# Moving row normalisation to VectorE, re-ordering the last attention step and the padding writes, and adding unread fp32 products on TensorE

**Profiler page.** The page is one execution under the profiler, slowest core; times in us unless marked ns, Lnnn a source line. Parts: engine busy times, 40 slices in busy tenths (PEclk is TensorE's granted clock), DMA queues, the critical chain, the costliest instruction groups (busy, mean ns, idle before and its releaser), DMA issues.

```text
span 332.9 us, 6880 instructions
## 1 busy us (share of the span) xinstructions
PE 262.9 (79%) x2020; PEld 209.3 (63%) x2020; DVE 182.9 (55%) x545; ACT 169.8 (51%) x402; POOL 144.7 (43%) x268
## 2 busy tenths in 40 slices
PE   0666889998998998898989773467989699999700
PEld 0453656676666776676667441247989699999700
DVE  6168857877768787768887792023631111111225
ACT  2223556876777666866786654224333233333423
POOL 4320203532544154648642667321577744444500
PEclk9996799999999999999999998565999799999955
DMA  4981011110111001111110105102477666676066
GB/s 117 297 239 32 2 36 37 32 27 16 29 34 35 13 22 35 44 32 46 49 33 19 52 18 174 50 8 79 146 201 201 200 200 188 186 189 180 16 186 194
DMA packets 40790, 30.76 MB, mean 92 GB/s; under 512 B 5157, under 2 KB 34603, under 8 KB 40754
## 3 DMA queue, kind: packets, MB, share of 16 engines
q1 hardware_dynamic: 38482, 26.11, 29.7%
q0 software_dynamic: 2272, 4.22, 3.6%
HBM read 19.60 MB, written 6.71 MB: 79 GB/s over the span
## 4 chain that ended last, share of the span: by engine, by line
PE 48%; DVE 13%; DMA 9%; issue 7%; POOL 6%; SPq 6%; ACT 4%; POOLq 0%; DVEq 0%
PE p_mix L821 11%; DVE nmax L1070 5%; PE p_max L618 5%; PE p_v L642 5%; DMA k_p<-k_t 5%; PE p_v L832 5%; PE p_b L832 5%; SPq L346 4%; PE p_x L587 3%; PE p_mix L631 3%; POOL slots L511 3%; PE p_b L660 2%; DMA ctx_sb<-results 2%; PE p_k L594 1%; ACT on_t L917 1%
## 5 line engine op out<-in xcount | busy, mean ns | idle before, releaser
L1070 DVE TENSOR_REDUCE nmax<-p_max 128x4 f32<-128x512 f32 x128 | 85.3, 681 | 12.2 <-PE p_max L618 11.5
L904 ACT ACTIVATE prob<-p_mix 128x512 f32<-128x512 f32 x128 | 72.6, 596 | 19.5 <-PE p_mix L631 18.3
L618 PE MATMUL p_max<-k_p,u_t 128*128 128x512 f32 x128 | 53.6, 444 | 8.4 <-DMA k_p<-k_t 6.2
L631 PE MATMUL p_mix<-u_t,k_p 128*128 128x256 f32 x256 | 57.1, 314 | 2.2 <-DMA u_t<-nmax_t 1.6
L557 POOL DMA_INDIRECT results<-ys,dest x39 | 38.0, 974 | 37.0 <-DVE dest L1346 30.3
L631 PEld LDWEIGHTS p_mix<-u_t,k_p 128*128 128x128 f32 x256 | 41.4, 193 | 13.6 <-ACT prob L904 7.2
L992 ACT ACTIVATE hid_t<-p_mix 128x512 f32<-128x512 f32 x39 | 23.3, 597 | 52.2 <-PE p_mix L821 52.2
L821 PE MATMUL p_mix<-xs_t,w 128*128 128x128 f32 x312 | 46.2, 294 | 2.8 <-ACT xs_t L986 2.8
L821 PEld LDWEIGHTS p_mix<-xs_t,w 128*128 128x128 f32 x312 | 40.3, 202 | 5.1 <-issue 3.1
L511 POOL DMA_INDIRECT slots<-rows_x,slot x32 | 32.0, 1000 | 9.2 <-issue 7.5
L642 PE MATMUL p_v<-prob,v_pad 128*32 128x256 f32 x512 | 35.1, 393 | 0.0
(11 more groups left out here) (174 smaller groups left out, 435.0 us busy)
## 6 DMA issues: line engine op xcount, KB each, us to landing
w<-in_L_ffn_w1s_dram SPq DMA_DIRECT2D x39, 256.0 KB
k_p<-k_t SPq DMA_DIRECT2D x64, 64.0 KB
xs<-slots SPq DMA_DIRECT2D x39, 64.5 KB, 2.7
w_all<-in_L_ffn_w2s_dram SPq DMA_DIRECT2D x8, 256.0 KB, 5.3
x_sb<-results SPq DMA_DIRECT2D x4, 256.0 KB, 4.1
ctx_sb<-results SPq DMA_DIRECT2D x4, 256.0 KB, 5.2
out_dram<-y_sb SPq DMA_DIRECT2D x4, 256.0 KB, 2.7
x_sb<-in_x_dram SPq DMA_DIRECT2D x1, 768.0 KB
```

Of the source, the lines that this page charges most:

```text
L618: nc.tensor.matmul(p_max[k % 2][:, :], u_t[u][:, g, t, :], k_p[u][:, g, :, :].rearrange("p q s -> p (q s)"), start=True, stop=True).then_i ...
L631: m = nc.tensor.matmul(p_mix[h % 2][:, 256 * k:256 * k + 256], k_p[u][:, h // 2, HALF * (h % 2) + k, :], u_t[u][:, h // 2, :, :].rearrange ...
L904: nc.scalar.activation(prob[:, h // 2, HALF * (h % 2):HALF * (h % 2) + HALF, :].rearrange("p k n -> p (k n)"), p_mix[h % 2][:, :], ACT.Exp ...
L1070: nc.vector.tensor_reduce(nmax[:, :, k % G, k // G], p_max[k % 2][:, :].rearrange("p (n s) -> p n s", s=S), AX.X, ALU.max, negate=True).th ...
```

**Old kernel.**

- median of 3 runs: 334.94 us (334.38 to 335.51)
- the profiled execution's own time: 334.86 us
- its span in the profile: 332.9 us
- PE busy: 262.9 us, 79%
- DVE busy: 182.9 us, 55%
- ACT busy: 169.8 us, 51%
- POOL busy: 144.7 us, 43%
- mean granted clock of TensorE: 0.92

**Task.**

```python
x = x + xattn(layernorm(x), ctx, ctx, wq1, wk1, wq2, wk2, wv, wo, gain)
#   attn = softmax(s1) - gain * softmax(s2);  o = attn @ vp;  o normalised per head;  o @ wo.T
x = x + ffn(layernorm(x), gate_w, w1s, w2s)
#   logits = xf @ gate_w;  top 2 of softmax(logits), renormalised to sum 1
#   out = sum over e of combine[:, e] * (silu(xf @ w1s[e]) @ w2s[e])
```

**Patch.** The subtraction and scaling that makes the rows to be scattered (`rows`) goes from GpSimd to VectorE. `turn_rows(3)`, which stood in the middle of attention step 15 on TensorE, goes behind the end of the attention, with its copy on ScalarE. In most steps the transposes of the next keys (`turn_keys`) come earlier. The scatters are spread differently over steps 13 to 15. The writes of zero rows by the DMA queue of SyncE come before the loads of tile 12 instead of behind those of tile 14. The first two tiles are turned behind the last attention output instead of ahead of it. Six calls of one fp32 product of 128x128 by 128x512 into `p_max[1]` are put between the end of the attention and the first tiles; nobody reads what they write.

```diff
@@ SyncE
             for j in range(AHEAD, N_FIRST, AHEAD):
+                if j == 3 * AHEAD:
+                    sp.wait_ge(pads_ready, 1)
+                    sp.load(entry[:E], pad_row[0:1, :])
+                    for e in range(E):
+                        row = sp.snap(entry[e], min_val=e * REGION, max_val=e * REGION + N_TOK)
+                        sp.dma_start(slots[bass.ds(row, T), :], zeros[:, 0:ROW]).then_inc(padded, 16)
                 for k in range(read_entries(j)):
                     load_tile(j + k, k)
                     load_up(j + k, k)
-            sp.wait_ge(pads_ready, 1)
-            (the same load and eight dma_start)
             sp.wait_ge(tiles_ready, 2)
@@ GpSimd
-            def rows(b):
-                pool.wait_ge(ln_s, 2 * b + 2)
-                nc.gpsimd.tensor_scalar(rows_x[:, 0, b, 0:D], y_sb[:, b, :], moments[:, b, 0:1], col[:, 5, b:b + 1],
-                                        ALU.subtract, ALU.mult).then_inc(rows_made, 1)
                     if i == 13:
-                        dispatch(1, k, 1)
+                        dispatch(1, (0, 2, 3)[k], (2, 1, 1)[k])
                     if i == 14:
-                        dispatch(1, (3, 4, 6)[k], (1, 2, 2)[k])
+                        dispatch(1, (4, 6, 7)[k], (2, 1, 1)[k])
                     if i == 15:
-                        dispatch(2, (0, 4, 6)[k], (4, 2, 0)[k])
+                        dispatch(2, (0, 4, 5)[k], (4, 1, 1)[k])
-                if i >= 2:
-                    rows(i - 2)
             copy_rows(B - 2)
-            rows(B - 1)
             copy_rows(B - 1)
@@ TensorE, step(i)
+                if most and i not in GATED_AT and i not in RANKED_AT:
+                    turn_keys(i + 2)
                 maxima(2)
                 score_mix(i, u, 2)
                 maxima(3)
-                if most:
+                if most and (i in GATED_AT or i in RANKED_AT):
...
-                if i == B - 1:
-                    turn_rows(3)
                 mix(i, u, 0)
@@ TensorE, behind the attention
+            def keep_warm(count):
+                for _ in range(count):
+                    nc.tensor.matmul(p_max[1][:, :], ones[:, :], w2_all[:, 0, :, :].rearrange("p c d -> p (c d)"), start=True, stop=True)
+
             turn_norm(B - 2)
             mix(B - 1, (B - 1) % LIVE, 2)
             mix(B - 1, (B - 1) % LIVE, 3)
             project_out(B - 2)
+            turn_mix(B - 1)
+            turn_rows(3)
+            pe.wait_ge(weights_loaded, 16 * E)
+            pe.wait_ge(max_found, 8 * B)
+            keep_warm(1)
             gate(3)
-            turn_mix(B - 1)
+            keep_warm(2)
...
-            pe.wait_ge(weights_loaded, 16 * E)
-            pe.wait_ge(max_found, 8 * B)
+            for j in range(3):
+                read_expert(j)
+            turn_norm(B - 1)
+            keep_warm(1)
+            project_out(B - 1)
+            keep_warm(1)
             turn_tile(0)
             turn_tile(1)
             up(0)
-            for j in range(3):
-                read_expert(j)
-            turn_norm(B - 1)
-            project_out(B - 1)
             turn_rows(4)
             gate(4)
             turn_rows(5)
             up(1)
             gate(5)
+            keep_warm(1)
@@ ScalarE
+                if most and i not in GATED_AT and i not in RANKED_AT:
+                    keep_keys(i + 2)
                 exp(i, 2)
-                if most:
+                if most and (i in GATED_AT or i in RANKED_AT):
                     keep_keys(i + 2)
...
-                if i == B - 1:
-                    keep_rows(3)
...
+            keep_rows(3)
             scales(B - 2)
             head_scale(B - 1)
+            keep_norm(B - 1)
             keep_tile(0)
+            scales(B - 1)
             keep_tile(1)
-            keep_norm(B - 1)
             keep_rows(4)
-            scales(B - 1)
@@ VectorE
+            def rows(b):
+                dve.wait_ge(ln_s, 2 * b + 2)
+                nc.vector.tensor_scalar(rows_x[:, 0, b, 0:D], y_sb[:, b, :], moments[:, b, 0:1], col[:, 5, b:b + 1],
+                                        ALU.subtract, ALU.mult).then_inc(rows_made, 1)
                 if more:
                     keep_max(i + 1)
+                if i == B - 1:
+                    rows(i - 2)
                 if tail:
                     sum_squares(i - 1)
+                if 2 <= i < B - 1:
+                    rows(i - 2)
...
             sum_squares(B - 1)
-            keep_dest(0)
-            keep_dest(1)
+            rows(B - 2)
             residual(B - 1)
             stats_of(B - 1)
             moments_of(B - 1)
+            keep_dest(0)
+            keep_dest(1)
+            rows(B - 1)
             keep_dest(2)
```

**Estimate beforehand.** TensorE's order was taken to bound the kernel where the change acts. Sum: 334.9 - 8 (hand-over) - 4 (tile 15) + 1 (unread products) - 2 (clock) - 1 (attention) = about 321 us, range 316 to 327.

**Outcome.** Faster: a run takes 3.2% less time than it did.

| | before | after |
|---|---|---|
| median (range) | 334.66 us (332.94 to 335.51, 4 runs) | 323.33 us (322.10 to 325.74, 4 runs) |
| profiled execution's own time | 334.86 us | 324.34 us |
| its span | 332.9 us | 322.5 us |
| mean granted clock | 0.92 | 0.944 |

The ratio is 0.9677, with a 95% interval of 0.9602 to 0.9751. The kernel became faster by about 11.3 us; 321 was forecast, in a range of 316 to 327.

What follows compares the result with a forecast made beforehand.

Steps and rivals of the forecast that it cites:

- The hand-over: End of attention: transpose of `on` for batch 14 no longer waits for the last exponentials; near 208 us instead of 216.16.
- The wait for the tiles of the fourth part: Before tile 15: zero rows written earlier remove the 2.53 us wait and slow products behind it, about 4 us together.
- The unread products: Between attention and tiles: six products charged 1 us; the first tiles' products nearer full clock give 2 us back.
- Most fall into waits: Most of the six unread products, 0.6 to 0.9 us each, twice that at half clock, run during waits; 1 us charged.
- The attention: Attention steps: VectorE's new operations cost perhaps 2 us, earlier keys take back perhaps 3 us; 1 us saved.
- The 2 us charged for VectorE's 14 new operations: In the attention: 14 more VectorE operations of about 0.3 us each, perhaps 2 us of them on the path.

**Why the prediction was right, and which terms were not.**

**Main cause.** The kernel is faster by 11.3 us (334.66 to 323.33) chiefly because TensorE no longer stands still in the last attention step. It waited 8.04 us there for `rows(13)`, the rows of batch 13, which GpSimd made only behind eight scatters of about 1 us each, and everything up to the end of the kernel is listed behind that wait. From the last transpose of the score maxima to the transpose of `on` (the normalised attention output) for batch 14 the trace went from 19.95 us to 11.08, 8.9 us less. Up to the second product of tile 5 (`down(5)`) 2.9 us of that were lost again, so of the 10.4 us by which the span became shorter this hand-over makes 6.0, the earlier end of the attention 4.1 and the tiles 0.3. Either of two parts of the change nearly suffices to end the wait: with the transposes of those rows alone put back into the step, the stretch to `on` took 13.17 us and the kernel 325.0; with `rows` alone put back on GpSimd 11.88 and 327.9; with both put back the wait returned with 3.73 us, the stretch took 17.10 us and the kernel 333.05, 99.1% of the time before. Not all of that last time is the wait's: 4.2 of the 8.3 us between its span and that of the kernel after came from an attention that ended later, and 3.6 from the stretches of the hand-over. The new spread of the scatters may help too, since six instead of eight stood ahead of `rows(13)` in that run, by an estimate from their spacing 2.5 us; it was not undone by itself. VectorE makes the same rows in 0.33 us where GpSimd needs 0.80, but that is the small part: what counts is that they no longer queue behind scatters. The Trainium skill, "Trainium Architecture — The Big Picture", section "The five engines, in one table", says that GpSimd is not for streaming elementwise work, being about 2x slower than VectorE; this trace agrees, with 2.4x, and shows the queue to weigh more than the rate.

**The hand-over, 8 us forecast.** The prediction had the transposes no longer hold the last exponentials, with five or six scatters of GpSimd still ahead of `on` for batch 14. That was right in mechanism and size: six stood there, and the stretch became 8.9 us shorter.

**The wait for the tiles of the fourth part, 4 us forecast.** This step failed: "The zero rows are written earlier, under the tiles of the first parts, so the wait of 2.53 us before tile 15 goes". It went, and one of 2.58 us came at tile 12, with products at 1.2 GHz behind it (2.07 us for eight). The eight writes take the SyncE queue 5.58 us, the load of tile 12 stands behind them in the same queue, and it lands 2.7 us after its issue. From `down(5)` to the end of the span the trace gained 0.3 us instead of 4. So the wait was moved, not taken away. With the late order put back alone the kernel took 327.4 us and waited 3.58 us at tile 15; but the kernels with the early order waited anything from 2.53 to 4.01 us at tile 12, and the intervals of the ratios overlap (0.9763 against 0.9677), so what the early order is worth stays open.

**The unread products, +1 and -2 us forecast.** The step that failed is "Most fall into waits". A pair of them ran from 209.74 to 213.29 us while `on` for batch 15 was ready at 209.7, because TensorE takes its list in order and they stood ahead of the transpose. At 1.2 GHz two of them take 3.5 us; without them the transpose waited 0.46 us for `on`. With them the clock came back sooner: the first eight products of the tiles took 1.13 us instead of 2.04. Without them the same stretch, up to `down(5)`, was 1.75 us shorter and the kernel took 323.7 us: no difference that the runs can tell from 323.3. The Trainium skill, "TensorE: Matmul & The Clock Gate", section "What's actually happening", has the clock set by how busy the array has been of late; the traces agree, with 2.4 GHz from 216 us where the products kept the engine busy from 206, and 1.2 GHz until 222 us where they were left out.

**The attention, 1 us forecast.** Mis-sized: it ended 4.1 us earlier. The 2 us charged for VectorE's 14 new operations are not seen; with `rows` back on GpSimd the last maxima came at 194.0 us, later than the 192.1 to 193.1 with them on VectorE. The products that wait for the keys' transfer waited 6.2 us before and 2.1 after; with the keys' transposes alone put back late it was 4.2 us and the kernel took 326.6, but it was 4.2 us too in the run with early keys and both other parts put back. How the 4.1 us divide stays open, since executions with the same attention code differ by up to 2.3 us.

**The sum.** 321 was forecast and 323.3 measured because the errors met, and that is in part luck: from the transpose of `on` for batch 14 to `down(5)` 1 us less was forecast and the trace has 2.9 more (1.75 of it the products, the other 1.1 in the new order of that stretch, which no run took apart), and the zero rows gave 0.3 us instead of 4; against that stand 3 us too little for the attention and 1 for the hand-over.

**What to carry to other kernels.**

- When an engine's wait names a small operation, read the list of that operation's engine: the cost may be the queue ahead of it. Taking it off that queue or listing its consumer later each removes the wait, and the second of the two adds little.
- A transfer that is issued earlier in an in-order queue delays the loads behind it. Count the issue time (eight writes, 5.58 us) and the next load's own time to land (2.7 us, over 5 in one run) against the slack before booking the old wait as saved.
- Filler work for the clock is free only where it is shorter than the wait at the speed it will really run at. Ahead of what is about to become ready it holds that up; the other order was not tried here.

**What the runs showed of the hardware.**

- The clock can stay at 1.2 GHz through a long stretch of unbroken work: by the profile TensorE was busy for all of 206 to 213.5 us (among it six small products of the gate, 1.3 us) at a granted 0.50. In the run with both parts put back, the same pair of products took 1.96 us for four instructions instead of 3.76, at a granted clock of 0.93 from 219 to 222 us; the same filler thus costs very different amounts in kernels that differ little.

```profile
219.86 1.96 PE L797 MATMUL p_max<-w_all,ones 128*128 128x512 f32 x4
```

- Eight issues of the same writes by the SyncE queue took 4.04 to 5.64 us in six kernels that have them in the same place, and 4.04 us in both that have them in the other. In the kernel after the excess is one issue of 1.87 us.
- A load behind these writes landed 2.7 us after its issue in one execution and over 5 us after it in another (with the keys put back late).
